# Graph attention on one core: edges written out with two node numbers to a register, softmax in two streams with the weight as exp of a difference with a logarithm

### Which function is being tuned?

```python
def _gat(x, src, dst, W, a_s, a_d, bias):
    G, Jn, _ = x.shape
    H, C = a_s.shape
    h = (x @ W).reshape(G, Jn, H, C)
    es = jnp.einsum('gjhc,hc->gjh', h, a_s)[:, src]
    ed = jnp.einsum('gjhc,hc->gjh', h, a_d)[:, dst]
    e = jax.nn.leaky_relu(es + ed, 0.2)
    m = jnp.full((G, Jn, H), -jnp.inf, e.dtype).at[:, dst].max(e)
    w = jnp.exp(e - m[:, dst])
    den = jnp.zeros((G, Jn, H), e.dtype).at[:, dst].add(w)
    alpha = w / den[:, dst]
    out = jnp.zeros((G, Jn, H, C), e.dtype).at[:, dst].add(alpha[..., None] * h[:, src])
    return out.reshape(G, Jn, H * C) + bias

for W, a_s, a_d, bg, R, g, b in layers:      # output widths 64, 128, 64; 4 heads
    h = _gat(x, src, dst, W, a_s, a_d, bg)
    res = x @ R
    x = jax.nn.gelu(_layer_norm(h + res, g, b), approximate=False)
```

### What does the change do?

The loops over the edges (four rounds of 37) and over the statistics (ten rounds of 10) are written out. The node numbers of two neighbouring edges are packed into one integer; 48 of 74 packed numbers stay in registers, and the other 26 are loaded over the first 26 within the loop, whose numbers are loaded again ahead of the next layer's softmax. Each edge takes its number out of the register with one register operation. The softmax runs for each of the two sequences by itself, in turn, on `M2[:, bb]`, `E2d[:, bb]` and `F2[:, bb]`; the leaky slope is a scaled copy on ScalarE and a maximum on VectorE that reads PSUM; the weight is exp(e - m - ln(sum)) where it was exp(e - m) times the reciprocal of the sum.

```diff
+    SHIFT = 4096; NPK = NE // 2; KEEP = 48
-    EDGES = 37
-    LOAD = 19
+    LOAD = 26
...
+        def node(eng, reg, regs, e):
+            packed = regs[e // 2 % KEEP]
+            if e % 2:
+                eng.reg_alu(reg, packed, 12, ALU.logical_shift_right)
+            else:
+                eng.reg_alu(reg, packed, SHIFT - 1, ALU.bitwise_and)
+            return nc.s_assert_within(eng.snap(reg, min_val=0, max_val=SHIFT - 1), 0, J - 1, ...)
...
 # GpSimd
-                        pool.wait_ge(sm_dve, lp * N_SM + N_SM)
-                        with pool.Fori(0, NE // EDGES) as i:
-                            for a in range(0, EDGES, LOAD):
-                                w = min(LOAD, EDGES - a)
-                                pool.load(src[a:a + w], srt_i[0:1, 0, bass.ds(i * EDGES + a, w)])
-                            for q in range(EDGES):
...
+                        if lp:
+                            load(pool, src, 0, 0, NPK - KEEP)
+                        pool.wait_ge(sm_act, lp * N_SA + N_SA)
+                        for e in range(NE):
+                            if e == 2 * KEEP:
+                                load(pool, src, 0, KEEP, NPK)
+                            j = node(pool, here, src, e)
+                            pool.wait_ge(added, lp * NE + e + 1)
+                            pool.tensor_tensor(prod[:, e % RING, ...], hb[l][:, :, bass.ds(j, 1), :]...,
+                                E[:, :, :, e:e + 1].to_broadcast([P, 2, H, C]), ALU.mult).then_inc(prod_ready, 1)
 # ScalarE
-                        act.activation(Ef, Ef, ACT.Exp).then_inc(sm_act, 1)
+                        act.preload_act_table_set("natural_log_exp_and_others")
...
+                            act.activation(M2[:, bb]..., PJ[:, 2 * bb:2 * bb + 2, 0:2 * NE], ACT.Copy, scale=0.2)
+                            act.activation(M2[:, bb], E2d[:, bb], ACT.Exp).then_inc(sm_act, 1)
+                            act.activation(F2[:, bb], M2[:, bb], ACT.Ln).then_inc(sm_act, 1)
+                            act.activation(E2d[:, bb], E2d[:, bb], ACT.Exp).then_inc(sm_act, 1)
 # VectorE
-                        v.scalar_tensor_tensor(Ef, Ef, 0.2, Ef, ALU.mult, ALU.max).then_inc(sm_dve, 1)
+                            v.tensor_tensor(E[:, bb]..., M2[:, bb]..., PJ[:, 2 * bb:2 * bb + 2, 0:2 * NE], ALU.max)
...
-                        v.reciprocal(M[:], M[:]).then_inc(sm_dve, 1)
-                        v.tensor_tensor(Ef, Ef, M[:], ALU.mult).then_inc(sm_dve, 1)
+                            v.wait_ge(sm_act, lp * N_SA + 7 + bb)
+                            v.tensor_tensor(E2d[:, bb], E2d[:, bb], F2[:, bb], ALU.subtract).then_inc(sm_dve, 1)
...
+                        for e in range(NE):
+                            if e == 2 * KEEP:
+                                load(v, dst, 1, KEEP, NPK)
+                            j = node(v, there, dst, e)
+                            v.wait_ge(prod_ready, lp * NE + e + 1)
+                            v.wait_ge(added, lp * NE + e + RING)
...
-                        with v.Fori(0, 2 * J // 10) as i:
-                            for q in range(10):
...
+                        for nd in range(2 * J):
+                            ins = v.bn_stats(stats[:, nd, :], acc[l][:, nd, :])
```

More of the change, by code:

```diff
@@ L38, in embed_stage @@
     RING = 4
-    EDGES = 37
-    LOAD = 19
+    SHIFT = 4096
+    NPK = NE // 2
+    KEEP = 48
+    LOAD = 26
     E1, E2 = P, NE - P
@@ L43, in embed_stage @@
     LOW = -3.0e38
-    assert J % 2 == 0 and NE % EDGES == 0 and P < NE <= KEY and 2 * J <= P
+    assert J % 2 == 0 and NE % 2 == 0 and NPK < 2 * KEEP and P < NE <= KEY and 2 * J <= P
     with ExitStack() as ctx:
@@ L64, in embed_stage @@
         Ef = E[:].rearrange("p b h e -> p (b h e)")
+        E2d = E[:].rearrange("p b h e -> p b (h e)")
+        F2 = F[:].rearrange("p (b n) -> p b n", b=2)
+        M2 = M[:].rearrange("p (b n) -> p b n", b=2)
         def at(home, first, *shape):
@@ L89, in embed_stage @@
         srt = sb("srt", [P, 2, NE])
-        srt_i = sb("srt_i", [1, 2, NE], I32)
+        nodes = at(Ef, 6 * NE, 2, NE)[0:1]
+        pack = at(M, 7 * P, 2, NPK)[0:1]
+        pack_i = sb("pack_i", [1, 2, NPK], I32)
         hot = sb("hot", [P, 2, NE])
@@ L158, in embed_stage, with load @@
         waits_met = sem("waits_met")
-        N_SM, N_ST = 10, 6
+        N_SM, N_SA, N_SP, N_ST = 18, 10, 4, 6
         def apart(eng):
             eng.sem_inc(waits_met, 1)
+        def load(eng, regs, side, first, last):
+            for a in range(first, last, LOAD):
+                w = min(LOAD, last - a)
+                at = a - first
+                eng.load(regs[at:at + w], pack_i[0:1, side, a:a + w])
+        def node(eng, reg, regs, e):
[4 more added lines that the diff above has]
+                eng.reg_alu(reg, packed, SHIFT - 1, ALU.bitwise_and)
+            return nc.s_assert_within(eng.snap(reg, min_val=0, max_val=SHIFT - 1), 0, J - 1,
+                                      skip_runtime_bounds_check_because="the numbers are clamped to J - 1 before they are packed")
         def in_turn(*steps):
@@ L229, in _ @@
                                                 ).then_inc(rows_loaded, 16)
-                src = [pool.alloc_register(f"g_src{q}") for q in range(EDGES)]
+                src = [pool.alloc_register(f"g_src{q}") for q in range(KEEP)]
+                here = pool.alloc_register("g_here")
                 pool.wait_ge(set_dve, 1)
+                load(pool, src, 0, 0, KEEP)
                 for pb in range(PB):
@@ L234, in _ @@
                         lp = pb * 3 + l
-                        pool.wait_ge(sm_dve, lp * N_SM + N_SM)
-                        with pool.Fori(0, NE // EDGES) as i:
-                            for a in range(0, EDGES, LOAD):
-                                w = min(LOAD, EDGES - a)
-                                pool.load(src[a:a + w], srt_i[0:1, 0, bass.ds(i * EDGES + a, w)])
-                            for q in range(EDGES):
[L241 to L250, removed]
+                        C = COUT[l] // H
+                        if lp:
[6 more added lines that the diff above has]
+                            pool.wait_ge(added, lp * NE + e + 1)
+                            pool.tensor_tensor(
+                                prod[:, e % RING, :, 0:COUT[l]].rearrange("p b (h c) -> p b h c", c=C),
+                                hb[l][:, :, bass.ds(j, 1), :].rearrange("p b o (h c) -> p b (o h) c", c=C),
+                                E[:, :, :, e:e + 1].to_broadcast([P, 2, H, C]),
+                                ALU.mult).then_inc(prod_ready, 1)
             @block.scalar
@@ L278, in _ @@
                             continue
-                        S0 = (pb * 3 + l) * 3
-                        act.wait_ge(sm_pe, (pb * 3 + l) * 2 + 1)
+                        lp = pb * 3 + l
+                        act.preload_act_table_set("natural_log_exp_and_others")
                         for bb in range(2):
-                            ins = act.copy(esT[0:2 * J, bb, :], TB[bb][0:2 * J, :])
-                        ins.then_inc(sm_act, 1)
-                        act.wait_ge(sm_pe, (pb * 3 + l) * 2 + 2)
+                            act.wait_ge(sm_pe, lp * N_SP + 1 + bb)
+                            act.copy(esT[0:2 * J, bb, :], TB[bb][0:2 * J, :]).then_inc(sm_act, 1)
                         for bb in range(2):
-                            ins = act.copy(E[:, bb].rearrange("p (a h) e -> p a (h e)", a=2), PJ[:, 2 * bb:2 * bb + 2, 0:2 * NE])
-                        ins.then_inc(sm_act, 1)
-                        act.wait_ge(sm_dve, (pb * 3 + l) * N_SM + 5)
-                        act.activation(Ef, Ef, ACT.Exp).then_inc(sm_act, 1)
+                            act.wait_ge(sm_pe, lp * N_SP + 3 + bb)
+                            act.activation(M2[:, bb].rearrange("p (a n) -> p a n", a=2), PJ[:, 2 * bb:2 * bb + 2, 0:2 * NE],
+                                           ACT.Copy, scale=0.2).then_inc(sm_act, 1)
+                        for bb in range(2):
+                            act.wait_ge(sm_dve, lp * N_SM + 9 + bb)
+                            act.activation(M2[:, bb], E2d[:, bb], ACT.Exp).then_inc(sm_act, 1)
+                        for bb in range(2):
+                            act.wait_ge(sm_dve, lp * N_SM + 15 + bb)
+                            act.activation(F2[:, bb], M2[:, bb], ACT.Ln).then_inc(sm_act, 1)
+                        for bb in range(2):
+                            act.wait_ge(sm_dve, lp * N_SM + 17 + bb)
+                            act.activation(E2d[:, bb], E2d[:, bb], ACT.Exp).then_inc(sm_act, 1)
                         act.wait_ge(st_dve, (pb * 3 + l) * N_ST + 5)
@@ L360, in _ @@
                                 ins = pe.transpose(TB[bb][0:2 * J, hd * P:(hd + 1) * P], esd[:, bb, hd, :], ident[:])
-                        ins.then_inc(sm_pe, 1)
-                        pe.wait_ge(sm_act, lp * 3 + 1)
+                            ins.then_inc(sm_pe, 1)
```

(69 more changed lines are left out.)

### Where does the old version spend its time?

The page is one execution under the profiler, slowest core; times in us unless marked ns, Lnnn a source line. Parts: engine busy times, 40 slices in busy tenths (PEclk is TensorE's granted clock), DMA queues, the critical chain, the costliest instruction groups (busy, mean ns, idle before and its releaser), DMA issues. The chain is left out here.

```text
span 6606.6 us, 61824 instructions
## 1 busy us (share of the span) xinstructions
PE 3922.7 (59%) x13720; PEld 2255.7 (34%) x13720; DVE 5696.4 (86%) x7287; ACT 3224.4 (49%) x5503; POOL 4768.9 (72%) x3338
## 2 busy tenths in 40 slices
PE   3213213114666767767767667677677676667777
PEld 3102212112333333333334334333333333245556
DVE  3667557654999999999999999999999999967778
ACT  1112102112656666666666666666665665544445
POOL 3352331530999999999999999999999999923334
PEclk9956557555899999999999999999999999988888
DMA  1000000002444444444444444444444444400000
GB/s 26 0 0 10 1 0 1 10 0 60 150 164 161 164 168 159 165 165 161 171 161 166 166 159 166 167 160 167 165 161 167 161 161 170 156 4 2 2 2 2
DMA packets 171432, 694.53 MB, mean 105 GB/s; under 512 B 27969, under 2 KB 34626, under 8 KB 171138
## 3 DMA queue, kind: packets, MB, share of 16 engines
q1 hardware_dynamic: 169608, 688.25, 28.9%
q0 software_dynamic: 1536, 3.14, 0.2%
HBM read 684.77 MB, written 6.55 MB: 105 GB/s over the span
## 5 line engine op out<-in xcount | busy, mean ns | idle before, releaser
L768 POOL TENSOR_TENSOR m_hs<-m_u,m_BC 128x1280 f32<-128x1280 f32 x1024 | 2994.5, 2924 | 69.9 <-DVE m_u L1125 69.9
L984 PE MATMUL m_PS<-m_pr,ident 128*128 128x512 f32 (+1 forms) x6144 | 2500.7, 545 | 900.9 <-DVE m_pr L1108 900.8
L1100 DVE TENSOR_TENSOR_SCAN m_hs<-m_PS,m_hs 128x640 f32<-128x640 f32 x2048 | 2937.7, 1469 | 5.1 <-POOL m_hs L768 3.0
L825 ACT ACTIVATE m_PS<-m_dt,m_A 128x640 f32<-128x640 f32 x2048 | 1613.4, 794 | 911.6 <-DVE m_hs L1100 897.9
L984 PEld LDWEIGHTS m_PS<-m_pr,ident 128*128 128x128 f32 x6144 | 1137.2, 195 | 2164.3 <-DVE m_pr L1108 1126.4
L775 POOL TENSOR_TENSOR m_pr<-m_hs,m_BC 128x384 f32<-128x384 f32 x1024 | 1088.3, 1063 | 183.2 <-DVE m_hs L1100 178.2
L246 POOL TENSOR_TENSOR g_prod<-g_hbuf,g_E 128x128 f32 (+1 forms) x888 | 476.8, 573 | 926.3 <-issue 916.4
L1108 DVE TENSOR_TENSOR m_pr<-m_hs,m_PS 128x896 f32<-128x896 f32 x1024 | 1082.3, 1057 | 7.7 <-DVE m_hs L1100 7.6
L814 ACT COPY m_PS<-m_BC 128x448 f32<-128x448 f32 x1024 | 546.4, 534 | 155.6 <-DVE m_pr L1108 107.1
L291 ACT ACTIVATE g_rstd<-g_rstd 128x100 f32<-128x100 f32 x6 | 1.7, 286 | 925.9 <-DVE g_rstd L538 925.9
L323 PE MATMUL g_TB<-ident,g_nrm 128*128 128x128 f32 x200 | 64.4, 323 | 638.0 <-DVE g_nrm L459 633.3
(11 more groups left out here) (240 smaller groups left out, 4512.7 us busy)
## 6 DMA issues: line engine op xcount, KB each, us to landing
m_BC<-m_scr SPq DMA_DIRECT2D x1024, 640.0 KB, 3.7
m_scr<-m_CB SPq DMA_DIRECT2D x32, 160.0 KB, 4.2
m_hs<-in_cwr SPq DMA_DIRECT2D x4, 512.0 KB, 3.8
out<-f_res SPq DMA_DIRECT2D x20, 64.0 KB, 1.5
m_inw<-in_in_w SPq DMA_DIRECT2D x4, 256.0 KB, 3.8
m_dtw<-in_dw SPq DMA_DIRECT2D x4, 256.0 KB, 3.5
m_xw<-in_xw SPq DMA_DIRECT2D x8, 64.0 KB, 3.6
m_outw<-in_ow SPq DMA_DIRECT2D x4, 128.0 KB, 3.3
```

The source lines that it names most:

```text
L768: pool.tensor_tensor(hs[:, g % RH], u[:, p % 2], BC[:, g % UB:g % UB + 1, 0:S].to_broadcast([P, DT, S]), ALU.mult).then_inc(w_ready, 1)
L825: act.activation(half[d], dt_[:, p % 2, d], ACT.Exp, scale=A[:, l, d, n:n + 1]).then_inc(da_ready, 1)
L984: ins = pe.matmul(Y[:, a:e], ident[:], pr[:, g % RP, a:e], start=False, stop=False, skip_group_check=True)
L1100: v.tensor_tensor_scan(hs[:, g % RH, d, :], half[d], hs[:, g % RH, d, :], 0.0, ALU.mult, ALU.add).then_inc(scan_done, 1)
```

### How fast was the old version?

| | before |
|---|---|
| median of three runs | 6605.51 us (6603.3 to 6608.14) |
| profiled execution, its own time | 6608.62 us |
| its span | 6606.6 us |
| VectorE (DVE) busy | 5696.4 us, 86% |
| GpSimd (POOL) busy | 4768.9 us, 72% |
| TensorE (PE) busy | 3922.7 us, 59% |
| ScalarE (ACT) busy | 3224.4 us, 49% |

### What was expected?

VectorE's dependent sums were taken to set the edge loop's pace, unchanged at about 0.43 us in 64-channel layers; 6605.5 minus 150 (register loads), 15 (statistics) and 54 (softmax) gives 6386 us, between 6350 and 6430.

### What happened to the run time?

Run time went down by 1.7%.

The changed kernel takes 6493.69 us (6485.74 to 6498.97) beside 6605.09 us before: ratio 0.983, 95% interval 0.9813 to 0.9847. That is 111 us less; the forecast was 219 us less.

A forecast was written before the change was run, and what follows sets the result against it.

The forecast's parts named there:

- the pace of the edge loop: Graph stage, 64-channel layers: each VectorE sum waits for the one before, so about 0.43 us an edge was to stay.
- Register loads: Heads of the rounds of 37 edges: VectorE's 192 us of waits for GpSimd fall to 42, saving 150 us.
- Row statistics: Statistics loop of the graph stage: written out, it loses most of 19 us of idle time, saving 15 us.
- Softmax: Softmax chain, 26.7 us on VectorE a layer: two streams save some 9 us a layer, 54 us in all.
- The register arithmetic: Edge loop: arithmetic per edge replaces that on loop counters and should hide under the wait for the sum before.
- The prediction's worst case: Edge loop: unrolled code with register arithmetic costs 0.27 us more for 888 edges, 240 us, ending about 6626; slower 0.03.

### Why was the prediction wrong?

The failed step is the pace of the edge loop: each VectorE sum waits for the sum before it, and the prediction said "That wait stays, so I expect the pace to stay", 0.43 us an edge in the 64-channel layers. The wait stayed, but it moved to a worse place, and the pace became 0.50 and 0.73 us. The main cause that the change won only 111 us: between the end of one sum and the start of the next now stands a separate semaphore instruction. A sum waits for its product and for the sum before; one of the two waits stands on the address computation, the other is an instruction of its own, and here the one that ends last, for the sum before, got the separate instruction. The edge loops, apart from their stops for register loads, took 641 us instead of 477. Swapping the two waits in the source, and nothing else, gave 6347.8 us, 146 us less; one such instruction ahead of each sum in the kernel before cost 233 us.

Most of that is not the instruction's own 0.07 us but what it does to the order. The end of a sum frees the next sum and GpSimd's next product together. Before, the sum started 143 ns after it, ahead of the product, and took 291 ns. Now it starts after 211 ns; where the product has started at 176, the sum takes 522 ns. At the start of a loop GpSimd is still busy with its last product and comes second, so the pace is 0.50 us; a single stall of VectorE's sequencer (0.37 us at 165.1 us in the first layer; what caused it is not shown) lets GpSimd go first, and from there the pace is 0.73 us. Holding GpSimd back by two empty instructions ahead of each product gave 6391.4 us, 102 us less than the changed kernel. In the 64-channel layers the later of a sum and a product that overlap ends a fixed time after the end of the earlier, however far apart the two started. Where the sum was first, by 16 to 39 ns after the change and 52 to 102 ns before it, the product ended 267 to 272 ns after the sum; where the product was first, by 30 to 36 ns after the change, the sum ended 144 to 148 ns after the product. The Trainium skill says in "SBUF — State Buffer", section "SBUF: two separate sides", that VectorE with two inputs in SBUF and GpSimd reading SBUF share a port pair, which the first of them holds for its whole instruction. The traces agree in both orders, but for about 0.14 us: by that much the later one ends sooner than its own length alone (410 ns the product, 291 ns the sum) after the end of the earlier.

The other steps, in the order of the forecast:

- Register loads, 150 us expected: about 152. The stops within the loops fell from 152 to 37 us, and the wait of 6.4 to 6.7 us ahead of each first product fell to 0.3 or 0.4, 37 us in six layers. The size was right, read from the trace. A load cost 0.22 us a register where 0.21 was read, as the loads of 4.03 us are those of 18 registers and not of 19; and the loads ahead of the loop were taken to be free, while shorter loads on VectorE took 6 us net out of the six layers ahead of the first product.
- Row statistics, 15 us expected: 68 by the trace, and 73 when their loop was put back alone. The idle time of 19 us was the wrong thing to count. With addresses from registers a statistic started every 0.23 us, the pace of the address arithmetic on VectorE's sequencer; with constant addresses the same instructions start every 0.13 us (64 channels) and 0.19 us (128). That makes some 49 of the 68 us, and the idle time most of the rest.
- Softmax, 54 us expected: 60 (9 us ahead of it, and 8.4 us a layer from its first instruction to the last, which took 26.7 us and takes 18.3). The size is right by the trace; no run changed it alone.
- The register arithmetic was expected to hide, and it does: the address arithmetic of 111 to 114 ns runs while a sum of 291 ns does. The prediction's worst case, 240 us lost to it, named it as the danger; a loss of that order came (164 us in the loops), but from the place of a wait.

Together 152 + 68 + 60 - 164 gives some 115 us, beside 111 measured; the rest of the graph stage took some 4 us more.

### What carries over to other kernels?

Where an instruction waits for two things, find out which wait arrives last and have nothing between it and the work: here two lines swapped were worth 146 us, more than the whole change. When two engines are released by one event and slow each other, read from the trace who starts first, since 0.03 us decided 0.23 us an edge, and adding instructions to the engine off the path was a gain. Do not take the busy time of small back-to-back instructions with register addresses as their cost without them: here the arithmetic for the addresses set their pace, and writing out a loop of 600 of them was worth 73 us.

### What did the runs show of the hardware?

A load of registers from SBUF depends on its start address. Loads of 18 to 26 registers that began on a multiple of 16 bytes, counted from the start of the table, took 1.5 to 2.3 us, about 0.08 to 0.11 us a register; all others, on both engines, took 4.0 to 6.1 us, about 0.22 us a register. Moving VectorE's table by 8 bytes took its loads of 26 from 5.8 to 2.07 us, and its one load of 22 from 1.84 to 4.95 us. The Trainium skill gives about 200 ns a register in "Runtime: NRT & Kernel Launch", section "Instruction fetch mechanics", for the register loads that the runtime puts in; the loads from SBUF here come near it where they begin elsewhere, and for those on 16 bytes the measured 0.08 us (2.07 us for 26) decides.

The paces of the edge loop last: that of 0.73 us held for up to 46 edges in a row, and a single longer step (0.71 to 1.09 us) or the reload moved the loop to it; the way back to 0.50 us came at such a step too, or without one. In the 128-channel layers the loop went from 0.77 to 1.08 us at the reload and kept that for 46 of the 52 edges that were left.
